# A selective-scan block with a mixture of experts on 8 cores: rows of C stored ahead of the spread B, the last C product in two parts, small work in another order

## The chip, the cores and the metric

The kernel runs on the 8 cores of one Trainium2 chip, one program on all of them with different data. The time is device microseconds of the slowest core. The engines are TensorE (PE; its weight loads are listed apart as PEld), VectorE (DVE), ScalarE (ACT), GpSimd (POOL) and SyncE (SP), which here issues every DMA.

## What is computed

Each of the 4 x 1024 tokens (128 wide) passes a Mamba block and then a block of experts. With everything shortened:

```python
xn = rmsnorm(layernorm(x)) * norm_scale
u, z = split(xn @ in_proj_w + in_proj_b)
u = silu(conv1d(u))                            # causal, 4 taps
dt = clip(softplus((u @ dt_in_w + ...) @ dt_out_w + ...), 0.001, 0.1)
b, c = tanh(u @ b_proj_w + ...), tanh(u @ c_proj_w + ...)
# for each of 16 states s and 256 channels:
h[t] = exp(dt[t] * a[s]) * h[t-1] + dt[t] * u[t] * b[t, s]
y[t] = sum over s of h[t] * c[t, s]  +  u[t] * d
x1 = x + layernorm(x0 + (y * silu(z)) @ out_proj_w + ...)
xt = layernorm(x1)                             # then: top 2 of 8 experts
out = x1 + layernorm(sum over e of weight[e] * (relu(xt @ W1[e]) @ W2[e]))
```

## The kernel before, in words

A core owns 512 tokens of one sequence and also gets the 512 tokens before them. Channels (256, in two halves of 128, `H = 2`) lie on the partitions during the scan; tokens lie on the partitions in the layer norms and the experts.

The program has four stretches.

1. **Start (to about 30 us).** Norms, projections and convolution of the tokens before. SP stores the 16 rows of B in DRAM (`b_rows`, L415) and reads them back spread over all partitions into `b_bc` (L422), in the groups of states that `GROUPS` (L81) names.
2. **Shares (about 30 to 64 us).** For each state, what the tokens before leave in the scan is one weighted sum, so no scan is needed for them: POOL (and DVE, for half of every second state) makes `db = dtu * b` (L516, L519, L1129), ACT the exponentials (L671), DVE product and sum (L1143). The projections of the own tokens run between these as pieces. B's rows of the own tokens are stored and spread in the same way (the loop `for c in range(2)`, L412), and after that loop SP stores the rows of C (`c_rows`, L428), waits for it, and spreads four of them to the tile `trow` (L432) for POOL.
3. **Scans (about 64 to 112 us).** The own tokens are cut into 384 and 128 (`SUB`, index j). Step n = 16 j + s does state s of part j: ACT makes the decays (L658), POOL `db` (L548), DVE scans (L1160), and the states are multiplied by C: `times_c`, on DVE (L1173), or on POOL for states 2, 5, 8 and 11 (`POOL_C`, L532). PE spreads the rows of C from `c3` with one-hot matrices (`spread_c`, L845) and sums the products into PSUM by transposing matmuls with accumulation (`sum_y` calls `add_to_y`; all transposes have line L755). When the 16 products of the first part are in, ACT copies the sum `Y` from PSUM in two instructions, 512 and 256 columns (`take_y`, L683, into `trow`), PE transposes it back, DVE multiplies by silu(z) (`times_z`, L1180), PE projects (`project_out`, L883), DVE adds the input and takes statistics (`add_x0`, L1188, L1191), POOL raises to the power -0.5 (`rstd`, L459), DVE scales and adds (`add_x`, L993, tile `xc`), PE transposes, ACT copies (`take_xn1T`, L688, L691) and the experts begin.
4. **Experts (about 112 us to the end).** For each of 8 experts PE multiplies by W1 (`expert_in`, L912, into `HT`), ACT applies relu (L709, L713), PE multiplies by W2 (`expert_out`, L924, into four banks of `G` and `CB`), DVE weighs and adds (`mix`, L1264 and L1266, tile `acc`). Expert work of the first 384 tokens overlaps the scans of the last 128, whose own experts come last. Then `stats_o` (L955, L962, L966), `rstd` (L459), and `finish`: on POOL for the first 384 tokens (three L466, then the add L471), on DVE for the last 128 (L986, L993). SP stores each part of the result (L439).

Each engine runs its own list in order. What stands between the steps of the scans is set by the table `WHEN` (L390): each piece has a due time for j = 0 and one for j = 1, in steps from n = 16, and `run` calls those that are due after each step, sorted by time. Times of 16 and more come after the last step. On DVE a step of the loop is: scan n, then the C product of n - 1, then the pieces. POOL has its own short table: powers, and `finish`. An expert's product may overwrite its bank only once the mix four before it is done (`mixed`).

## Time and profile before

| What | us |
|---|---|
| median of 3 runs (lowest, highest) | 154.96 (154.18, 159.13) |
| the profiled execution, its own time | 155.23 |
| its span, slowest core (core 3) | 153.7 |
| spans of the other cores | 151.7 to 153.1 |
| DVE busy, share of the span | 130.6, 85% |
| PE busy | 110.5, 72% |
| POOL busy | 93.4, 61% |
| ACT busy | 90.5, 59% |

The span runs from the first to the last instruction of a core. Busy shares are means over stretches with different limits, so each stretch has to be read by itself, and since the time is that of the slowest of 8 cores, more than one core.

### The profile page before, as it was taken

The page shows a single profiled execution, that of the slowest core. Times are in us where ns is not written, and L with a number is a line of the kernel's source. Part 1 is how long each engine was busy: PE and PEld are TensorE (multiplying, and loading weights), DVE is VectorE, ACT ScalarE, POOL GpSimd, SP SyncE. Part 2 cuts the span into 40 slices and gives each one's busy share as a digit, 9 for nine tenths or more (in the row PEclk, how much of TensorE's full clock was granted, in tenths as well). Part 3 has the DMA queues.
Part 4 walks back from the last instruction along what each step waited for, and adds up shares of the span by engine and source line. Part 5 has one row for each costly group of instructions (what it writes and reads, how often), then busy time and mean ns, then how long its engine had stood idle before and what let it go on. Part 6 is the DMA issues. An engine that isn't in the chain of part 4 may idle for free.

```text
span 153.7 us, 2616 instructions; the slowest of 8 cores (151.7 to 153.7 us)
## 1 busy us (share of the span) xinstructions
PE 110.5 (72%) x481; PEld 68.8 (45%) x481; DVE 130.6 (85%) x310; ACT 90.5 (59%) x220; POOL 93.4 (61%) x89
## 2 busy tenths in 40 slices
PE   5989889974693063117383957797979999999870
PEld 1333333320320020006163654696458778879760
DVE  2598967889999899999899999996798989487852
ACT  3038458395999977864738756527348973323310
POOL 4309230299999995999899999999403000030281
PEclk9999999999555555555577555569999999999996
DMA  3740007999990799829000049640000000000002
GB/s 75 130 166 0 2 9 102 303 313 290 299 330 20 181 309 309 281 51 164 11 2 0 0 39 65 79 96 2 2 0 0 0 6 0 0 0 4 0 4 68
DMA packets 6396, 14.27 MB, mean 93 GB/s; under 512 B 438, under 2 KB 4534, under 8 KB 5356
## 3 DMA queue, kind: packets, MB, share of 16 engines
...
q8 instruction: 4, 0.07, 0.2%
...
## 4 chain that ended last, share of the span: by engine, by line
PE 32%; issue 23%; DVE 19%; ACT 13%; POOL 9%; DVEq 1%; POOLq 1%; ACTq 0%
PE Y L755 8%; PE HT L912 7%; PE G L924 6%; POOL db L548 5%; ACT Y L671 3%; DVE db L1143 3%; DVE hs L1160 2%; POOL hc L532 2%; PE HT L813 2%; PE Y L765 2%; ACT G L671 2%; ACT CB L671 2%; PE CB L924 1%; PE G L799 1%; DVE acc L1266 1%
## 5 line engine op out<-in xcount | busy, mean ns | idle before, releaser
L755 PE MATMUL Y<-fw,hc 128*128 128x128 f32 x128 | 27.0, 363 | 13.2 <-POOL hc L532 9.8
L548 POOL TENSOR_TENSOR db<-dtu,b_bc 128x768 f32<-128x768 f32 x16 | 28.9, 1841 | 1.9 <-DVE dtu L1108 1.9
L755 PEld LDWEIGHTS Y<-fw,hc 128*128 128x128 f32 x128 | 21.9, 192 | 17.9 <-issue 16.6
L519 POOL TENSOR_TENSOR db<-dtu,b_bc 128x1024 f32<-128x1024 f32 x8 | 18.8, 2355 | 0.0
L912 PE MATMUL HT<-xn1T,w_sb 128*128 128x384 f32 (+1 forms) x64 | 16.7, 383 | 0.3 <-ACT xn1T L691 0.3
L516 POOL TENSOR_TENSOR db<-dtu,b_bc 128x512 f32<-128x512 f32 x8 | 10.1, 1266 | 7.9 <-DMA b_bc<-b_rows 7.9
L1160 DVE TENSOR_TENSOR_SCAN hs<-G,db 128x770 f32<-128x770 f32 x8 | 14.0, 1747 | 0.8 <-POOL hc L532 0.8
L1160 DVE TENSOR_TENSOR_SCAN hs<-HT,db 128x770 f32<-128x770 f32 x8 | 14.0, 1749 | 0.3 <-POOL hc L532 0.3
L459 POOL TENSOR_TENSOR rs_r<-rs_r,neg_half 128x3 f32<-128x3 f32 (+1 forms) x2 | 1.8, 918 | 19.8 <-DVE rs_r L966 19.8
L924 PE MATMUL G<-w_sb,hT 128*128 128x128 f32 x96 | 13.0, 279 | 0.7 <-DVE acc L1264 0.7
L713 ACT ACTIVATE hT<-HT 128x384 f32<-128x384 f32 x16 | 7.9, 491 | 9.0 <-PE HT L912 8.8
L671 ACT ACTIVATE Y<-early,rw 128x512 f32<-128x512 f32 x16 | 10.5, 684 | 3.7 <-DVE early L1092 2.9
L736 ACT ACTIVATE carry<-hs 128x2 f32<-128x2 f32 x16 | 3.3, 204 | 15.0 <-DVE hs L1160 15.0
L924 PEld LDWEIGHTS G<-w_sb,hT 128*128 128x128 f32 x96 | 11.6, 191 | 1.0 <-issue 0.9
L1143 DVE SCALAR_TENSOR_TENSOR db<-Y,db 128x512 f32<-128x512 f32 x16 | 10.6, 689 | 1.6 <-POOL db L516 1.0
L548 POOL TENSOR_TENSOR db_last<-dtu,b_bc 128x256 f32<-128x256 f32 x16 | 11.0, 743 | 0.0
L912 PEld LDWEIGHTS HT<-xn1T,w_sb 128*128 128x128 f32 x64 | 9.7, 191 | 2.6 <-issue 0.5
L658 ACT ACTIVATE HT<-dt,rw 128x384 f32<-128x384 f32 (+1 forms) x22 | 10.5, 510 | 0.0
L834 PE MATMUL G<-xnT,fw 128*128 128x512 f32 x4 | 4.1, 1133 | 7.5 <-DVE zs L1117 7.5
L1160 DVE TENSOR_TENSOR_SCAN hs<-early,db_last 128x258 f32<-128x258 f32 x13 | 9.0, 689 | 0.6 <-ACT early L658 0.5
L658 ACT ACTIVATE early<-dt,rw 128x128 f32<-128x128 f32 x26 | 8.9, 393 | 0.0
L658 ACT ACTIVATE G<-dt,rw 128x384 f32<-128x384 f32 x16 | 8.6, 564 | 0.0
...
## 6 DMA issues: line engine op xcount, KB each, us to landing
...
```

Source lines behind the costliest of these rows:

```text
L516: last = gp.tensor_tensor(half(big(db, s), 0), half(dtu[BEFORE], 0), b_bc[:, s * T:(s + 1) * T], ALU.mult)
L519: last = gp.tensor_tensor(halves(big(db, s)), halves(dtu[BEFORE][:, :]), b_bc[:, s * T:(s + 1) * T].unsqueeze(1).to_broadcast([P, H, T]), ...
L548: gp.tensor_tensor(halves(flat_db(n))[:, :, 1:], of_sub(dtu[OWN], j), part(b_bc[:, s * T:(s + 1) * T], j).unsqueeze(1).to_broadcast([P, H, ...
L658: last = ac.activation(halves(flat_decay(n))[:, h, 1:], part(half(dt, h), j), ACT.Exp, scale=rest("a_log", h * states + s, 1))
L671: ac.activation(reach(s, h), later[:, h * (T + 1):h * (T + 1) + T], ACT.Exp, scale=rest("a_log", h * states + s, 1)).then_inc(reach_done, 1)
L713: ac.activation(hT[n % 2][:, k * SUB[j]:(k + 1) * SUB[j]], hidden(j, e, k), ACT.Relu).then_inc(relu_done, 1)
L755: return mm(dst, src, first("ident"), start=start, stop=stop, is_transpose=True)
L834: mm(z_at[h], first("win", inner + h * P, P), xnT_tokens(OWN), start=True, stop=False)
L912: mm(hidden(j, e, k), w1_sb[:, e * d_ff + k * P:e * d_ff + (k + 1) * P], xn1T[j][:, :], start=True, stop=True).then_inc(w1_done, 1)
L924: last = mm(tile(EO[n % len(EO)], t), tile(hT[n % 2][:, k * SUB[j]:(k + 1) * SUB[j]], t), w2_sb[:, (e * FH + k) * P:(e * FH + k + 1) * P], ...
L1143: last = ve.scalar_tensor_tensor(half(big(db, s), h), reach(s, h), 1.0, half(big(db, s), h), ALU.mult, ALU.mult, accum_out=carry[:, s * H ...
L1160: ve.tensor_tensor_scan(flat_hs(n), flat_decay(n), flat_db(n), 0.0, ALU.mult, ALU.add).then_inc(scan_done, 1)
```

## The change

Six edits, none of which changes what is computed:

- the first group of two states in `GROUPS` becomes two groups of one state;
- SP stores the rows of C right behind the rows of B of the own tokens, and no longer behind the last group of `b_bc`;
- the C product of the last state of the first 384 tokens (n = 15) is made in two instructions, of 2 x 256 and 2 x 128 elements; PE waits for the first alone (`hc_first`), and signals ACT (`y_bank`) when the first 256 tokens are summed, so that the first copy of `take_y` doesn't wait for the last two transposes;
- on DVE, in steps 18 and 19 the pieces run ahead of the C product (`PIECES_FIRST`);
- for the last tokens, mixes 0 and 1 go ahead of the statistics of the first tokens' output (`stats_o` from 17.35 to 17.91, `complete` of the last tokens from 17.9 to 17.95), and PE's and ACT's last `expert_in` and `relu` go one place sooner (`EXPERTS_LAST`);
- the output of the first 384 tokens is normalised by ACT (`norm_out`, Identity with scale and bias from tiles) and not by POOL, which makes the bias (`shift` = -mean x rstd) in two small instructions and then does the last add as before.

```diff
-    GROUPS = ((0, 2), (2, 4), (4, 8), (8, 12), (12, 16))
+    GROUPS = ((0, 1), (1, 2), (2, 4), (4, 8), (8, 12), (12, 16))
+    BANK_TOKENS = T // H
...
-        EXPERTS_LAST = [17.02] + [17.4 + 0.2 * e for e in range(1, n_exp)]
+        EXPERTS_LAST = [17.02] + [17.4 + 0.2 * e for e in range(1, n_exp - 1)] + [17.25 + 0.2 * (n_exp - 1)]
-            "keep_clock": (2.5, 2.7), "complete": (17.15, 17.9),
+            "keep_clock": (2.5, 2.7), "complete": (17.15, 17.95),
-            "stats_o": (17.35, 20), "rstd_o": (17.4, 20), "finish": (17.5, 20)}
+            "stats_o": (17.91, 20), "rstd_o": (17.4, 20), "finish": (17.5, 20)}
@@ sync
                 sp.dma_start(b_rows[c], bcT[c][B_AT:B_AT + states, :]).then_inc(b_stored[c], 16)
+                if c == OWN:
+                    sp.dma_start(c_rows, bcT[OWN][C_AT:C_AT + states, :]).then_inc(c_stored, 16)
                 sp.wait_ge(b_stored[c], 16)
...
-            sp.dma_start(c_rows, bcT[OWN][C_AT:C_AT + states, :]).then_inc(c_stored, 16)
             sp.wait_ge(c_stored, 16)
@@ gpsimd, finish(j), j = 0
                     pool.wait_ge(rstd_done["o"], j + 1)
-                    for t in range(ST[j]):
-                        last = gp.tensor_scalar(tile(acc[j], t), tile(acc[j], t), mv["o"][j][:, 2 * t:2 * t + 1],
-                                                rs["o"][j][:, t:t + 1], ALU.subtract, ALU.mult)
-                    last.then_inc(o_normed, 1)
-                    pool.wait_ge(o_normed, j + 1)
+                    means = mv["o"][j][:, :].rearrange("p (t k) -> p t k", k=2)[:, :, 0]
+                    gp.tensor_tensor(shift[:, :], means, rs["o"][j][:, 0:ST[j]], ALU.mult).then_inc(shift_ready, 1)
+                    pool.wait_ge(shift_ready, 1)
+                    gp.tensor_scalar(shift[:, :], shift[:, :], -1.0, 1.0, ALU.mult, ALU.mult).then_inc(shift_ready, 1)
+                    pool.wait_ge(o_normed, ST[j])
                     pool.wait_ge(full_ready, j + 1)
@@ scalar
             def take_y(j):
-                act.wait_ge(ysum_done, states * (j + 1) + j + 1)
                 for a in range(0, SW[j], T):
+                    if j == 0 and a == 0:
+                        act.wait_ge(y_bank, 1)
+                    else:
+                        act.wait_ge(ysum_done, states * (j + 1) + j + 1)
...
+            def norm_out(j):
+                if j == 0:
+                    act.wait_ge(shift_ready, 2)
+                    for t in range(ST[j]):
+                        ac.activation(tile(acc[j], t), tile(acc[j], t), ACT.Identity, bias=shift[:, t:t + 1],
+                                      scale=rs["o"][j][:, t:t + 1]).then_inc(o_normed, 1)
...
-            pieces += [(*WHEN["take_y"], take_y), (*WHEN["take_xn1T"], take_xn1T), (*WHEN["exp_logits"], exp_logits)]
+            pieces += [(*WHEN["take_y"], take_y), (*WHEN["take_xn1T"], take_xn1T), (*WHEN["exp_logits"], exp_logits), (18.9, LAST + 2, norm_out)]
@@ tensor
-            def add_to_y(j, src, begin, end):
+            def add_to_y(j, src, begin, end, last_product=False):
                 for t in range(ST[j]):
+                    if last_product and t * P == BANK_TOKENS:
+                        last.then_inc(y_bank, 1)
+                        wait_product(pe, states * (j + 1) - 1)
...
             def sum_y(n):
                 j, s = divmod(n, states)
-                wait_product(pe, n)
+                in_two = n == states - 1
+                if in_two:
+                    pe.wait_ge(hc_first, 1)
+                else:
+                    wait_product(pe, n)
@@ vector, times_c(n)
+                if n == states - 1:
+                    ve.tensor_tensor(halves(product(n))[:, :, 0:BANK_TOKENS], halves(flat_hs(n))[:, :, 1:1 + BANK_TOKENS],
+                                     c_of(n)[:, 0:BANK_TOKENS].unsqueeze(1).to_broadcast([P, H, BANK_TOKENS]),
+                                     ALU.mult).then_inc(hc_first, 1)
+                    ve.tensor_tensor(halves(product(n))[:, :, BANK_TOKENS:], halves(flat_hs(n))[:, :, 1 + BANK_TOKENS:],
+                                     c_of(n)[:, BANK_TOKENS:].unsqueeze(1).to_broadcast([P, H, SUB[j] - BANK_TOKENS]),
+                                     ALU.mult).then_inc(hc_done, 1)
+                    return
@@ vector, the loop over n
+            PIECES_FIRST = (states + 2, states + 3)
...
                 scan(n)
+                if n in PIECES_FIRST:
+                    run(pieces, s, s + 1)
                 if n and n != states and n - 1 not in POOL_C:
                     times_c(n - 1)
-                if j:
+                if j and n not in PIECES_FIRST:
                     run(pieces, s, s + 1)
```

DVE's list around steps 17 to 20, before (`hs` is a scan, `hc` a C product, `r0` and `st_r0` to `rs_r0` are add_x0, `xc0` is add_x):

```order
L1160 SCALAR_TENSOR_TENSOR hs<-HT,db_last 128x258
L1173 TENSOR_TENSOR hc<-hs,CB 128x256
L1188 TENSOR_TENSOR r0<-Y,x0b 128x128
L1188 TENSOR_TENSOR r0<-G,x0b 128x128
L1191 BN_STATS st_r0<-r0 128x6
L1188 TENSOR_TENSOR r0<-G,x0b 128x128
L1191 BN_STATS st_r0<-r0 128x6 x2
L962 BN_AGGR mv_r0<-st_r0 128x2 x3
L966 TENSOR_SCALAR rs_r0<-mv_r0 128x3
L1160 SCALAR_TENSOR_TENSOR hs<-early,db_last 128x258
L1173 TENSOR_TENSOR hc<-hs,G 128x256
L993 SCALAR_TENSOR_TENSOR xc0<-r0,rs_r0,xt1 128x128 x3
```

The same place on DVE now:

```order
L1181 SCALAR_TENSOR_TENSOR hs<-HT,db_last 128x258
L1217 TENSOR_TENSOR r0<-Y,x0b 128x128
L1217 TENSOR_TENSOR r0<-G,x0b 128x128
L1220 BN_STATS st_r0<-r0 128x6
L1217 TENSOR_TENSOR r0<-G,x0b 128x128
L1220 BN_STATS st_r0<-r0 128x6 x2
L983 BN_AGGR mv_r0<-st_r0 128x2 x3
L987 TENSOR_SCALAR rs_r0<-mv_r0 128x3
L1202 TENSOR_TENSOR hc<-hs,CB 128x256
L1181 SCALAR_TENSOR_TENSOR hs<-early,db_last 128x258
L1014 SCALAR_TENSOR_TENSOR xc0<-r0,rs_r0,xt1 128x128 x3
L1202 TENSOR_TENSOR hc<-hs,G 128x256
```

The product of step 17 (`hc<-hs,CB`) has moved from ahead of add_x0 to behind it, and that of step 18 (`hc<-hs,G`) from ahead of `xc0` to behind it; between `rs_r0` and `xc0` there stand one product and one scan in both.

DVE's list from the last mix of the first tokens on (`acc0` first, `acc1` last tokens; `st_o0` to `rs_o0` are the statistics of the first), before:

```order
L1266 SCALAR_TENSOR_TENSOR acc0<-CB,comb0,acc0 128x128 x3
L955 BN_STATS st_o0<-acc0 128x6 x3
L962 BN_AGGR mv_o0<-st_o0 128x2 x3
L966 TENSOR_SCALAR rs_o0<-mv_o0 128x3
L1264 TENSOR_SCALAR acc1<-G,comb1 128x128
L1207 TENSOR_SCALAR r1<-xc1,mv_x1 128x128
L1266 SCALAR_TENSOR_TENSOR acc1<-G,comb1,acc1 128x128 x2
L1266 SCALAR_TENSOR_TENSOR acc1<-CB,comb1,acc1 128x128
```

The same place on DVE now:

```order
L1295 SCALAR_TENSOR_TENSOR acc0<-CB,comb0,acc0 128x128 x3
L1293 TENSOR_SCALAR acc1<-G,comb1 128x128
L1295 SCALAR_TENSOR_TENSOR acc1<-G,comb1,acc1 128x128
L976 BN_STATS st_o0<-acc0 128x6 x3
L983 BN_AGGR mv_o0<-st_o0 128x2 x3
L987 TENSOR_SCALAR rs_o0<-mv_o0 128x3
L1236 TENSOR_SCALAR r1<-xc1,mv_x1 128x128
L1295 SCALAR_TENSOR_TENSOR acc1<-G,comb1,acc1 128x128
L1295 SCALAR_TENSOR_TENSOR acc1<-CB,comb1,acc1 128x128
```

Two mixes of `acc1` have moved ahead of the three rows of statistics; the eight mixes of `acc1` are the same.

PE's last rows (`HT<-xn1T1` is expert_in, the others expert_out), before:

```order
L924 MATMUL G<-w2_sb,hT0 128x128 x2
L912 MATMUL HT<-xn1T1,w1_sb 128x128 x2
L924 MATMUL G<-w2_sb,hT1 128x128 x2
L912 MATMUL HT<-xn1T1,w1_sb 128x128 x2
L924 MATMUL G<-w2_sb,hT0 128x128 x2
L924 MATMUL CB<-w2_sb,hT1 128x128 x2
```

The same rows of PE now:

```order
L933 MATMUL HT<-xn1T1,w1_sb 128x128 x2
L945 MATMUL G<-w2_sb,hT0 128x128 x2
L933 MATMUL HT<-xn1T1,w1_sb 128x128 x4
L945 MATMUL G<-w2_sb,hT1 128x128 x2
L945 MATMUL G<-w2_sb,hT0 128x128 x2
L945 MATMUL CB<-w2_sb,hT1 128x128 x2
```

The last expert_in has moved ahead of one expert_out, so that it follows the one before it (x4).

## Rows read from the trace of the kernel before

**Rows 1.** Span and mean granted TensorE clock, by core.

```profile
core 4: 153.1 us, clock 0.796
```

**Rows 2.** Core 3, stretches: us; busy PE, PEld, DVE, ACT, POOL; clock; DMA.

```profile
31.20:64.70 33.50, 15.74 (x24) 4.33 (x22) 32.87 (x85) 29.14 (x52) 31.62 (x18) 0.60 0.86 254
113.40:138.40 25.00, 24.95 (x159) 19.83 (x159) 20.65 (x66) 14.95 (x47) 2.70 (x5) 1.00 0.00 1
```

**Rows 3.** Core 3, timeline, first shares: start, us, engine, line, instruction, idle before.

```profile
29.71 1.26 POOL L516 TENSOR_TENSOR db<-dtu,b_bc 128x512 f32<-128x512 f32 x1 [7.93 <-DMA b_bc<-b_rows]
...
31.15 0.69 DVE L1143 SCALAR_TENSOR_TENSOR db<-Y,db 128x512 f32<-128x512 f32 x1 [0.97 <-POOL db L516]
```

**Rows 4.** Core 7, timeline, the same place.

```profile
27.49 1.58 POOL L516 TENSOR_TENSOR db<-dtu,b_bc 128x512 f32<-128x512 f32 x1 [6.03 <-DVE dtu L1101]
```

**Rows 5.** Core 3, timeline, POOL and DVE at the first C product on POOL.

```profile
61.09 12.79 POOL L548 TENSOR_TENSOR db<-dtu,b_bc 128x768 f32<-128x768 f32 x7 [1.88 <-DVE dtu L1108]
...
74.44 1.68 POOL L532 TENSOR_TENSOR hc<-hs,trow 128x768 f32<-128x768 f32 x1 [0.56 <-DMA trow<-c_rows]
...
76.29 1.76 DVE L1160 TENSOR_TENSOR_SCAN hs<-G,db 128x770 f32<-128x770 f32 x1 [0.66 <-POOL hc L532]
```

**Rows 6.** Core 7, timeline, from the last C product summed to xc.

```profile
101.78 0.84 PE L755 MATMUL Y<-fw,hc 128*128 128x128 f32 x6
...
102.72 0.87 ACT L683 ACTIVATE trow<-Y 128x512 f32<-128x512 f32 x2 [1.84 <-PE Y L755]
...
105.58 0.40 DVE L1173 TENSOR_TENSOR hc<-hs,CB 128x256 f32<-128x256 f32 x1
...
105.90 0.28 DVE L1188 TENSOR_TENSOR r<-Y,x0b 128x128 f32<-128x128 f32 x1
...
108.25 0.70 DVE L1160 TENSOR_TENSOR_SCAN hs<-early,db_last 128x258 f32<-128x258 f32 x1
108.32 1.28 POOL L459 TENSOR_TENSOR rs_r<-rs_r,neg_half 128x3 f32<-128x3 f32 x1 [1.92 <-DVE rs_r L966]
...
109.72 0.88 DVE L993 SCALAR_TENSOR_TENSOR xc<-r,rs_r,xt 128x128 f32<-128x128 f32 x3 [0.46 <-POOL rs_r L459]
```

**Rows 7.** Core 4, timeline, the same sum on PE.

```profile
102.47 1.49 PE L755 MATMUL Y<-fw,hc 128*128 128x128 f32 x6
```

**Rows 8.** Core 3, timeline, the power of the statistics of y.

```profile
117.04 0.90 POOL L459 TENSOR_TENSOR rs_y<-rs_y,neg_half 128x3 f32<-128x3 f32 x1
...
117.14 0.69 DVE L1160 TENSOR_TENSOR_SCAN hs<-early,db_last 128x258 f32<-128x258 f32 x1
```

**Rows 9.** Core 3, timeline, the end.

```profile
143.64 0.68 DVE L955 BATCH_NORM_STATS2 st_o<-acc 128x6 f32<-128x128 f32 x3
...
145.15 0.86 POOL L459 TENSOR_TENSOR rs_o<-rs_o,neg_half 128x3 f32<-128x3 f32 x1 [6.91 <-DVE rs_o L966]
...
145.51 0.68 PE L924 MATMUL G<-w_sb,hT 128*128 128x128 f32 x4 [0.70 <-DVE acc L1264]
...
146.20 2.35 POOL L466 TENSOR_SCALAR acc<-acc,mv_o,rs_o 128x128 f32<-128x128 f32 x3 [0.19 <-POOL rs_o L459]
...
148.76 0.99 POOL L471 TENSOR_TENSOR acc<-acc,r 128x384 f32<-128x384 f32 x1 [0.21 <-POOL acc L466]
149.17 0.35 DVE L1266 SCALAR_TENSOR_TENSOR acc<-CB,comb,acc 128x128 f32<-128x128 f32 x1 [0.58 <-PE CB L924]
...
150.60 0.56 POOL L459 TENSOR_TENSOR rs_o<-rs_o,neg_half 128x1 f32<-128x1 f32 x1 [0.85 <-DVE rs_o L966]
151.40 0.35 DVE L993 SCALAR_TENSOR_TENSOR acc<-acc,rs_o,r 128x128 f32<-128x128 f32 x1 [0.70 <-POOL rs_o L459]
```

**Rows 10.** Core 3, POOL by shape: xcount, busy us, mean ns, idle before.

```profile
L453 POOL TENSOR_SCALAR rs_y<-mv_y 128x3 f32<-128x3 f32 x1 | 0.5, 495 | 4.9 <-DVE mv_y L962 4.9
L455 POOL TENSOR_SCALAR rs_x<-mv_x 128x4 f32<-128x4 f32 x2 | 0.4, 193 | 3.3 <-DVE mv_x L962 3.2
```

**Rows 11.** Core 3, the same view, ACT.

```profile
L626 ACT ACTIVATE hc<-hs,fw 128x512 f32<-128x512 f32 x1 | 0.8, 812 | 0.1
```

6 lines of the change are left out of this document (4 added, 2 removed).

## The prediction

> **What bounds the kernel now.** I read the view by core first, because the time is that of the slowest core. Core 3 is slowest (span 153.7) and core 4 is close behind [rows 1], so a gain that core 3 alone has can move the time by 0.6 at most. Then the chain of waits and the busy times by stretch. From 31 to 65 us DVE is full (32.87 of 33.50), and in the expert stretch PE is (24.95 of 25.00, at full clock) [rows 2]: whatever lets a full engine begin sooner arrives at its other end undiminished. Between such stretches one piece of work waits for the next, and there the timeline is read instruction by instruction. Two full timelines, of core 3 and of core 7, show that they do the same and differ in three places only: the first shares, the first C product on POOL, and PE's clock near 100 us.
>
> **First shares (groups of one state).** In core 3 POOL begins at 29.71, when the spread rows of B land, and DVE is idle 0.97 for it [rows 3]. Core 7 waits for DVE's dtu and not for the DMA [rows 4]; so do cores 1, 2 and 4, while 0, 5 and 6 wait for the DMA as core 3 does. A first transfer of 256 KB in place of 512 KB should land sooner. Bounds: nothing (transfers behind it share the same 16 engines) to 0.9 (DVE's idle time less a start). I take 0.6 for core 3 and 0 for core 4. The second state's rows are needed only after POOL's first product, which hides their extra issue on SP.
>
> **Rows of C sooner.** In core 3 POOL's first C product waits 0.56 for its rows, and DVE's next scan 0.66 for POOL [rows 5]. SP stored C only after the last group of B, and then waited for the store. With the store issued some 20 us before, this wait goes: 0.56 in core 3. POOL is back to back from there to the last scans, so it is carried. In the 7 other cores there was no such wait: 0. On SP's queue one small store now stands ahead of the wait for B's rows, which is waited for anyway, and everything behind it is as it was. The four rows of C travel beside the last group of B, which POOL needs 15 us later.
>
> **C product in two parts.** PE does not really start sooner: the one-hot spread for step 17 stands ahead of the sum and still waits for the whole product. What is gained is that ACT's first copy follows 4 of 6 transposes. In core 7 the six take 0.84 and ACT starts when they end [rows 6]: 2/6 of 0.84 is 0.28. In core 4 the same six take 1.49, as TensorE's clock there is at 1.2 GHz and not 2.4 [rows 7]: 0.50. The second DVE instruction adds its start, 0 to 0.1, I take 0.05. ACT's second copy is not late, since the first takes over 0.5. Net 0.23 in cores 3 and 7, 0.45 in core 4.
>
> **Pieces ahead of the products in steps 18 and 19.** The C product of step 17 started at 105.58 and add_x0 at 105.90 [rows 6]: its 0.32 leaves the path. PE's projections keep pace, each tile being ready just before DVE's add. The product now lies beside POOL's power, as does the scan of step 19, and that of step 18 comes after xc. The power took 1.28, and xc came 0.12 after its end [rows 6]. It began 0.07 after a scan that reads two SBUF tiles; the same power of three columns took 0.90 for y and 0.86 for the output [rows 8, 9], and in both cases no such scan had just begun. With the product (whose C is in PSUM) first, the power should take 0.86 to 0.90, and the scan, begun 0.3 later, ends in time: 0.31 + 0.86 + 0.12 after rs_r, against 0.31 + 1.28 + 0.12. Bounds 0 and 0.42, I take 0.40. PE's 14 matmuls on zeros end before the first transpose of xc even so, by about 0.2. Queued behind the delayed product of step 18 is PE's sum of it, and then the first expert_in; the product is ready about 0.3 after the last xc, before ACT has copied the transposes. DVE itself gains only 0.6 of it, but later it waits for ACT, which follows PE.
>
> The Trainium skill (SBUF — State Buffer, "SBUF: two separate sides") says that GpSimd and a VectorE instruction with two SBUF inputs exclude each other, and whichever starts first holds the port for the whole instruction. The long power of [rows 6] agrees; the scan of [rows 8], which ran its usual 0.69 inside the power, does not. By the rule in full, the power would now block the scan; that is the fourth case below.
>
> Sum of the middle: 0.23 + 0.32 + 0.40 = 0.95 (core 3), 0.45 + 0.32 + 0.40 = 1.17 (core 4). PE is full from there to 138.4 [rows 2], so all of it arrives.
>
> **The end** (in core 3's times before, leaving out what is gained ahead). PE stood idle 0.70 until DVE's first mix of the last tokens [rows 9]. With two mixes ahead of the statistics, that wait goes, and with the last expert_in ahead of one expert_out the last expert_out starts near 147.4 and the last mix near 148.2 instead of 149.17. DVE could then ask for the last power 1.43 later, as before (149.17 to 150.60), at 149.6. But POOL must first finish the first tokens. Its power there moves back by the two mixes, some 0.54 (the two follow each other in 0.73, less 0.19 that the statistics waited for the mix before them): 145.69 instead of 145.15. It ends at 146.55, and 0.19 later comes `shift`. Two small POOL instructions: like ones took 0.193 and 0.495 [rows 10]; the long one began within a scan from SBUF. Here DVE is at mixes, which read the expert from PSUM, so I take 0.2 each, and 0.14 between: done at 147.28. Then three ACT instructions with scale and bias from tiles: one of 512 columns took 0.81 [rows 11], so one of 128 takes about 0.5 and each further one 0.35: 1.2, and with two hand-overs of 0.1 POOL's add starts at 148.7. It takes 0.99 [rows 9], until 149.7, and the last power starts at 149.72 against 150.60: 0.88 gained. With 0.5 for each small instruction the add ends at 150.3: 0.28 gained. ACT's relus are all done by 147.1, so nothing of the experts is queued behind the normalising; what is queued behind POOL's wait for it is just that last power. The identity needs no other table: the ACT list already has it. The first output DMA is issued as before and the last one 0.9 sooner, so they overlap more: 0 to 0.2, I take 0.08. The end gives 0.8, bounds 0.1 and 1.0.
>
> **Sum.** Core 3: 0.6 + 0.56 + 0.95 + 0.8 = 2.9, to 150.8. Core 4: 1.17 + 0.8 = 2.0, to 151.1. The others, at least 0.8 below core 3 before, gain 1.75 or more and stay below. The slowest is then core 4, 2.6 below 153.7. The execution took 155.23, so 1.53 lie around the span: 152.6. This execution was 0.27 above the median; as chance can put the low clock or a late DMA on any core, I leave that as margin and say 152.6, 1.5% below 154.96.
>
> **The rivals.**
> 1. POOL's tail becomes the bound. For: the last power is behind `shift`, ACT and the add, with 0.1 us of slack; against: small POOL instructions of 0.2. Price 0.6 of the end's 0.88; if the first power stays at 1.28 as well, 0.4 more. Time 153.2 to 153.6.
> 2. The start gives nothing: the 256 KB land as late as the 512 KB. Core 3 then ends at 151.4 and is slowest: 152.9. It is within the forecast's own range.
> 3. More is gained. The low clock of core 4 at 102 us cost 0.65 in one sum alone [rows 6, 7], and the sum before it ran the same. If PE, fed sooner, stays at full clock there, core 4 ends near 150.2 and the next core decides: 151.9, and with the low end of the runs before 151.4. Against: the low stretch came in two of eight cores with identical order, so it comes and goes by itself.
> 4. By the lock of the skill's page: the power goes first (0.31 + 0.86), and the scan of 0.70 then holds up xc until 1.87 after rs_r, against 1.71 before. The middle gives 0.56 less than I take: 153.2. Against it is the scan of [rows 8].
> 5. Slower. PE's clock falls to 1.2 GHz in the expert stretch, where PE is full. The six transposes at either level cost 1.49 and 0.84, so each us of such work becomes 1.77. A low stretch that covers 3.4 us of work takes back the 2.6 (from there it is slower), and one of 8 us costs 6.2: 158.8. Against: all cores were at full clock from 105 us, the 14 matmuls on zeros ahead of it stay, and PE's idle time before the experts gets shorter.
>
> **How the numbers follow.** Forecast (with 2 in its range) 0.52 for 152.6, own range 151.9 to 153.2; rival 1 0.18; rival 3 0.18; rival 4 0.08; rival 5 0.04. From 151.3 to 154.2 leaves out about 2 in 10, on both sides. A measurement of this kernel can tell about 2% from no change, that is 3.1 us. Faster than that, under 151.86, takes rival 3 and the edge of the forecast: 0.21. Slower by over 2% is most of rival 5: 0.03. The rest, 0.76, is within.
>
> **What would show it.** Right if: POOL's first share in all cores waits for DVE's dtu; the first C product on POOL waits for no DMA; ACT's first copy starts about 0.25 (0.5 at low clock) before the transposes end; rs_r's power takes under 0.95 and xc starts 1.3 after rs_r's last DVE instruction; the last mix is about 1.0 nearer to the start of PE's last stretch; the last power starts right behind POOL's add. Wrong if: the power is still 1.28, or the scan beside it starts late; `shift` takes 0.5 twice; the granted clock is under 1 between 105 and 145; the slowest core's end follows from another place than these.

## The result, and the profile after

| | before | changed |
|---|---|---|
| median of 6 runs of each on one chip, us | 154.57 | 152.88 |
| the profiled execution, its own time | 155.23 | 152.85 |
| its span, slowest core | 153.7 (core 3) | 151.3 (core 5) |
| spans of the other cores | 151.7 to 153.1 | 150.2 to 150.9 |
| slowest core: DVE, PE, POOL, ACT busy | 130.6, 110.5, 93.4, 90.5 | 130.5, 107.9, 91.0, 91.6 |

The ratio is 0.990, 95% interval 0.986 to 0.994: faster by 1.0%, clear of noise. The forecast was 152.6, with 151.3 to 154.2 around it. In some executions of nearly every kernel (two of the six before, one of the six after, many of the later ones) one die or both ran at a granted clock near 0.73 and the execution took some 5 to 8 us longer, so times and cores above 0.78 are compared with each other wherever there are any, and by them alone the medians here are 154.18 and 152.85.

The views again, now of the changed kernel. Its lines stand 4 lower on SP and POOL, up to 29 lower on DVE. First the view by core: the slowest is neither core 3 nor core 4.

```profile
core 3: 150.3 us, clock 0.790
core 4: 150.2 us, clock 0.827
core 5: 151.3 us, clock 0.823
```

Core 5, timeline, the first shares: start, us, engine, line, instruction, idle before.

```profile
27.54 0.69 DVE L1122 TENSOR_TENSOR dtu<-dt,early 128x512 f32<-128x512 f32 x1
...
29.00 1.27 POOL L520 TENSOR_TENSOR db<-dtu,b_bc 128x512 f32<-128x512 f32 x1 [6.66 <-DMA b_bc<-b_rows]
...
30.66 0.68 DVE L1164 SCALAR_TENSOR_TENSOR db<-Y,db 128x512 f32<-128x512 f32 x1
...
31.03 2.36 POOL L523 TENSOR_TENSOR db<-dtu,b_bc 128x1024 f32<-128x1024 f32 x1 [0.76 <-DMA b_bc<-b_rows]
```

POOL still waits for the DMA here, but DVE's first share (L1164) has no idle time in front of it any more, where core 3 before had 0.97 [rows 3]. It comes 3.12 behind dtu, in core 5 as in all others.

Core 3, timeline, from the last C product of the first tokens to xc.

```profile
100.38 0.68 DVE L1195 TENSOR_TENSOR hc<-hs,CB 128x512 f32<-128x512 f32 x1
...
100.98 0.41 DVE L1198 TENSOR_TENSOR hc<-hs,CB 128x256 f32<-128x256 f32 x1
...
101.72 0.82 PE L769 MATMUL Y<-fw,hc 128*128 128x128 f32 x6
102.43 0.87 ACT L690 ACTIVATE trow<-Y 128x512 f32<-128x512 f32 x2 [1.72 <-PE Y L769]
...
105.29 0.27 DVE L1217 TENSOR_TENSOR r<-Y,x0b 128x128 f32<-128x128 f32 x1
...
106.73 0.31 DVE L983 BATCH_NORM_AGGREGATE mv_r<-st_r 128x2 f32<-128x6 f32 x3
107.52 0.17 DVE L987 TENSOR_SCALAR rs_r<-mv_r 128x3 f32<-128x3 f32 x1 [0.48 <-DVE mv_r L983]
107.76 0.42 DVE L1202 TENSOR_TENSOR hc<-hs,CB 128x256 f32<-128x256 f32 x1
107.83 0.86 POOL L463 TENSOR_TENSOR rs_r<-rs_r,neg_half 128x3 f32<-128x3 f32 x1 [1.61 <-DVE rs_r L987]
108.10 0.69 DVE L1181 TENSOR_TENSOR_SCAN hs<-early,db_last 128x258 f32<-128x258 f32 x1
...
108.81 0.88 DVE L1014 SCALAR_TENSOR_TENSOR xc<-r,rs_r,xt 128x128 f32<-128x128 f32 x3
```

Against core 7 before [rows 6]: the copy starts 0.11 before the transposes end and not 0.10 after them, add_x0 comes 2.86 behind the copy instead of 3.18, the power takes 0.86 instead of 1.28, and the scan beside it runs its 0.69. New is the hole of 0.48 ahead of the rs_r addition, "for DVE" itself: DVE waits there for nothing but its own last aggregation, which has ended.

Core 3, timeline, the last logits and the end.

```profile
135.90 0.17 DVE L1247 COPY lg<-Y 128x8 f32<-128x8 f32 x1 [0.65 <-PE Y L916]
...
142.90 0.86 POOL L463 TENSOR_TENSOR rs_o<-rs_o,neg_half 128x3 f32<-128x3 f32 x1 [7.43 <-DVE rs_o L987]
...
143.69 0.35 DVE L1295 SCALAR_TENSOR_TENSOR acc<-CB,comb,acc 128x128 f32<-128x128 f32 x1 [0.46 <-DVE acc L1295]
143.90 0.19 POOL L470 TENSOR_TENSOR shift<-mv_o,rs_o 128x3 f32<-128x3 f32 x1
...
144.25 0.19 POOL L472 TENSOR_SCALAR shift<-shift 128x3 f32<-128x3 f32 x1 [0.16 <-POOL shift L470]
144.25 0.38 ACT L723 ACTIVATE hT<-HT 128x256 f32<-128x256 f32 x1 [0.84 <-PE G L945]
144.53 1.26 ACT L705 ACTIVATE acc<-acc,shift,rs_o 128x128 f32<-128x128 f32 x3
...
144.93 0.68 PE L945 MATMUL CB<-w_sb,hT 128*128 128x128 f32 x4 [0.58 <-ACT hT L723]
145.78 0.35 DVE L1295 SCALAR_TENSOR_TENSOR acc<-CB,comb,acc 128x128 f32<-128x128 f32 x1 [0.38 <-PE CB L945]
146.01 0.99 POOL L475 TENSOR_TENSOR acc<-acc,r 128x384 f32<-128x384 f32 x1 [1.57 <-ACT acc L705]
...
147.22 0.55 POOL L463 TENSOR_TENSOR rs_o<-rs_o,neg_half 128x1 f32<-128x1 f32 x1 [0.22 <-DVE rs_o L987]
148.01 0.35 DVE L1014 SCALAR_TENSOR_TENSOR acc<-acc,rs_o,r 128x128 f32<-128x128 f32 x1 [0.69 <-POOL rs_o L463]
```

From the last logits (135.90) the last mix is now 9.88 away; in core 3 before it was 10.48 (149.17 in [rows 9], and the logits in the row below). That is 0.60, not 1.0. PE's last product waits 0.58 for ACT's last relu (the 144.25 row of ACT). And the last power waits 0.22 for DVE: POOL's add is done by then. Core 3 before, timeline, its last logits:

```profile
138.69 0.17 DVE L1218 COPY lg<-Y 128x8 f32<-128x8 f32 x1 [0.65 <-PE Y L895]
```

These steps are the same in every core of a kernel to within 0.02 us, so each kernel can be put into one line. The exception is the first column: it gives the usual value, and cores whose granted clock was low at that place took longer (up to 4.76 in the changed kernel, 4.96 and 5.87 in cores 3 and 4 before). Times in us, from start to start, from the timelines of cores above 0.78; "scan 15" is the last scan of the first tokens, "logits" the copy of the last tokens' logits (L1247); the last column is the mean span over all such cores in all runs, with its standard error.

```
                     scan 15   copy of y  add_x0   xc to    logits to  logits to   mean span
                     to copy   to add_x0  to xc    logits   last mix   last DVE    of a core
before               4.68      3.18       3.82     27.10    10.48      12.71       152.2 (0.06)
changed              4.53      2.86       3.52     27.10     9.87      12.10       150.60 (0.05)
e4_scan_first        4.53      2.86       3.71     27.09     9.88      12.11       150.9 (0.1)
e5_best              4.53      2.86       3.15     27.10     9.60      12.03       150.24 (0.05)
e6_power_beside_scan 4.53      3.18       3.85     27.10     9.88      12.10       151.31 (0.05)
e7_norm_on_pool      4.53      2.86       3.52     27.10     9.87      12.33       150.88 (0.07)
e8_product_in_one    4.68      2.86       3.40     27.08     9.87      12.09       150.55 (0.06)
e9_groups_of_two     4.53      2.86       3.50     27.10     9.87      12.10       150.7 (0.1)
e10_rows_of_c_late   4.53      2.86       3.52     27.10     9.88      12.10       150.75 (0.07)
e11_old_end          4.53      2.86       3.50     27.10    10.76      12.98       151.52 (0.05)
e12_best_again       4.53      2.86       3.15     27.10     9.60      11.83       150.02 (0.05)
```

Before to changed: 0.15 + 0.32 + 0.30 + 0 + 0.61 = 1.38 in every core; the spans differ by 1.6, and the rest lies in the first shares.

### The profile page after: what moved, and what is told of

Same layout as the page of the kernel before. It is cut to its first block, busy times and chain, and to the rows that moved or that the text cites. A ratio compares the mean times of both kernels' runs of the same rounds, so it can differ in the third digit from the quotient of the medians.

```text
span 151.3 us, 2627 instructions; the slowest of 8 cores (150.2 to 151.3 us)
## 1 busy us (share of the span) xinstructions
PE 107.9 (71%) x481; PEld 65.4 (43%) x481; DVE 130.5 (86%) x311; ACT 91.6 (61%) x223; POOL 91.0 (60%) x88
## 4 chain that ended last, share of the span: by engine, by line
PE 31%; issue 23%; POOL 20%; DVE 15%; ACT 5%; DMA 2%; POOLq 1%; DVEq 1%; ACTq 0%; SPq 0%
PE HT L933 9%; POOL db L552 8%; PE G L945 7%; POOL db_last L552 4%; DVE db L1164 3%; PE Y L769 3%; PE CB L945 3%; POOL db L523 3%; PE HT L819 2%; PE HT L827 2%; POOL hc L536 2%; DVE hs L1181 2%; POOL db L520 2%; DMA gates<-tap_line 2%; PE G L813 1%
## 5 line engine op out<-in xcount | busy, mean ns | idle before, releaser
L769 PE MATMUL Y<-fw,hc 128*128 128x128 f32 x128 | 24.0, 330 | 12.6 <-POOL hc L536 9.2
L769 PEld LDWEIGHTS Y<-fw,hc 128*128 128x128 f32 x128 | 19.0, 173 | 17.4 <-issue 16.2
L1164 DVE SCALAR_TENSOR_TENSOR db<-Y,db 128x512 f32<-128x512 f32 x16 | 10.6, 688 | 0.6 <-ACT Y L675 0.5
```

The costliest lines, as they stand in the source:

```text
L769: return mm(dst, src, first("ident"), start=start, stop=stop, is_transpose=True)
L1164: last = ve.scalar_tensor_tensor(half(big(db, s), h), reach(s, h), 1.0, half(big(db, s), h), ALU.mult, ALU.mult, accum_out=carry[:, s * H ...
```

## The experiments

**Instructions that start late with nothing to wait for.** In the trace of the changed kernel three instructions start late although the wait ahead of them is over: the rs_r addition, the mix with acc<-CB (143.69 above) and the last relu. Counted with the waits from 0 they are numbers 443 and 699 of DVE and 443 of ACT, and 699 - 443 is 256. Theory A: an engine stalls wherever its list passes such a place. Theory B: the stall belongs to the instruction. The first two kernels shift the lists by waits that are satisfied long before, put where the engine idles.

```diff
+            for _ in range(5):
+                act.wait_ge(warm_ready, 1)
             act.wait_ge(first_loaded, 16)
             ac.activation(wplain[:, :], first("win", 0, P), ACT.Copy, scale=first("nscale")).then_inc(wplain_ready, 1)
```

> The changed kernel with five more semaphore waits of ScalarE, long satisfied, ahead of its wait for the first weights, where it idles for over 4 us: nothing is computed otherwise, but everything behind stands five places later in ScalarE's list. In the changed kernel the last relu of the last token tile, instruction 443 of ScalarE (counted from 0, waits included), starts 0.34 us after its last wait where its sisters take 0.06, and PE's last expert product waits 0.58 us for it. Theory A (an engine stalls for 0.2 to 0.4 us at fixed places of its list, 256 instructions apart: 443 and 699 of VectorE, 443 of ScalarE): the stall moves to what was number 438, a wait in which ScalarE waits 0.43 us for PE anyway, so it vanishes; the last relu starts 0.06 after its wait, the last mix comes 0.25 to 0.3 nearer to the last logits (9.87 us now, 9.6 expected), the core's span is 0.2 to 0.3 us shorter, the time 152.6 where the changed kernel has 152.9. Theory B (the stall belongs to this relu: the memory it reads or writes is taken, or its data come late): it stays at 0.3 us, and so does the last mix at 9.87.

```diff
+            for _ in range(17):
+                dve.wait_ge(ones_ready, 1)
             stats_x(BEFORE)
```

> The changed kernel with 17 more satisfied waits of VectorE ahead of its first statistics, where it idles 1.8 us for x (17 waits of 0.07 us fit). Instruction 443 of VectorE is then the wait behind the first scan of step 18 (0.68 us long), and 699 the wait ahead of the output statistics of the first tokens. Theory A (stalls at fixed places of the list): the gap of 0.42 us ahead of the rs_r addition (L987) falls to 0.05, and add_x0's first instruction to the rs_r power takes 2.2 us instead of 2.55; the gap of 0.40 us ahead of the mix with acc<-CB (number 699 now) is gone too, but 0.3 to 0.4 us turn up ahead of the bn_stats of the output of the first tokens, so the last mix gains nothing: the last logits come 0.35 us sooner, the last mix stays near 9.87 us behind them, span 0.35 us shorter, 152.5 us. Theory B (the stalls belong to these instructions): both gaps stay at 0.42 and 0.40, and the time at 152.9. Theory C (VectorE is held for some other cause there, say waits for PE that end at the same moment): the gap goes but the power starts no sooner.

All eight cores of both profiled executions were at 0.70 to 0.74, so the two are read against each other: each is the other's control. Core 3 of each, timeline, first with ACT shifted (L989, L725), then with DVE shifted (L987, L723):

```profile
108.70 0.17 DVE L989 TENSOR_SCALAR rs_r<-mv_r 128x3 f32<-128x3 f32 x1 [0.46 <-DVE mv_r L985]
...
150.94 0.38 ACT L725 ACTIVATE hT<-HT 128x256 f32<-128x256 f32 x1 [0.74 <-PE G L947]
```

```profile
108.31 0.17 DVE L987 TENSOR_SCALAR rs_r<-mv_r 128x3 f32<-128x3 f32 x1
...
151.18 0.38 ACT L723 ACTIVATE hT<-HT 128x256 f32<-128x256 f32 x1 [1.02 <-PE G L945]
```

The last relu came 9.23 behind the last logits with ACT shifted and 9.51 without, the last mix 10.83 against 11.11: 0.28 each, as A says. The rs_r addition came 2.14 behind add_x0 with DVE shifted and 2.50 without: 0.36, as A says. The first tokens' rs_o power was 0.20 later in the second kernel (7.18 against 6.99), where the stall of number 699 had been sent. B falls. The times that were expected (152.6 and 152.5) could not be tested: the medians were 159.86 and 159.73.

The third kernel has both shifts and 43 more waits of DVE behind scans in the middle.

```diff
+            MORE_WAITS = {states + k: 5 if k < 14 else 3 for k in range(6, 15)}
...
                 scan(n)
+                for _ in range(MORE_WAITS.get(n, 0)):
+                    dve.wait_ge(ones_ready, 1)
```

> The changed kernel with both shifts of the two kernels before, and 43 more satisfied waits of VectorE behind the scans of steps 22 to 30, five or three behind each, under scans of 0.5 to 0.68 us. Number 699 is then the wait for the last logits, where VectorE waits 0.58 us for PE. Theory A: no stall stands on the path any more: rs_r power 2.2 us after add_x0 (2.55 now), last mix 9.3 to 9.5 us behind the last logits (9.87 now), span 0.7 to 0.9 us shorter, 152.1 us; so the change with its stalls hidden gives about the 2.6 us that were forecast. If the 43 waits are not hidden behind the scans, the stretch from xc to the last logits grows from 27.1. Theory B: as the changed kernel, 152.9 or slower by the waits.

In its two cores above 0.78: add_x0 to xc 3.15 (as expected), last mix at 9.59 (expected 9.3 to 9.5, so that missed), but xc to the last logits 27.43, so 0.33 of the 0.37 was lost again. The likely reason is that the waits were not hidden: satisfied waits follow each other on DVE every 0.07, so by my estimate a step of 0.92 (scan and product) has room for about 13 instructions, and 5 more fill it. The next kernel tests it. The last mix gained the relu's 0.28 and nothing for DVE's own stall at number 699: in the cores at 0.73 it came at 10.83, as in the first kernel, which still has that stall, since the mixes there wait for PE in any case.

**The same without the waits in the middle.**

> The changed kernel with the two shifts that worked, and without the 43 waits in the middle: five satisfied waits of ScalarE and 17 of VectorE, all near the start where both idle. Theory A as the two kernels before have left it: add_x0 to xc 3.15 us instead of 3.52 (no stall at the rs_r addition), xc to the last logits 27.10 as in both kernels, since the engines were full behind it, last relu 0.28 us sooner and last mix 9.59 us behind the last logits instead of 9.87, last instruction of VectorE 11.82 behind them instead of 12.10. The stall at number 699 moves ahead of the output statistics of the first tokens and costs nothing. Sum 0.65 us less than the changed kernel: span of the slowest core 150.6, time 152.2, ratio to the kernel before 0.985. Rival (something else behind xc comes in time anyway, since with the 43 waits the 0.37 was lost again by the last logits): xc to the last logits 27.4, sum 0.3 us, time 152.55, ratio 0.987.

Each step is in the table: 3.15, 27.10, 9.60. The 27.10 says that all that xc gains arrives in these cores, and that the 0.33 had been the price of the 43 waits. One number missed: the last DVE instruction came at 12.03, not 11.82. The stall of number 699, now ahead of the first tokens' output statistics, does cost: shift, ACT's three and POOL's add are 0.20 later, and the last power waits for that add. Its one execution with all cores above 0.78 took 152.51, where 152.2 had been expected.

In the cores at 0.70 to 0.74, whose granted clock was 0.81 from 105 to 145 us and not 1.00, the gain does not arrive: add_x0 to xc and xc to the last logits are 3.79 and 31.72 with the stall at the addition (ACT shifted) and 3.43 and 32.07 without it (DVE shifted, and cores 2 and 3 of this kernel), 35.5 in sum in all of them. What bounds that stretch at the lower clock stays open; the relu's 0.28 does arrive there.

**The last version** sends number 699 to the wait for the last logits, where DVE idles 0.65, with waits put into real holes.

```diff
             def times_z(j):
+                for _ in range(30 * j):
+                    dve.wait_ge(ones_ready, 1)
                 dve.wait_ge(zs2_ready, H)
...
             def add_x0(j):
+                for _ in range(13 * j):
+                    dve.wait_ge(ones_ready, 1)
                 dve.wait_ge(x0b_ready, 1)
```

> The changed kernel with the five waits of ScalarE and 17 of VectorE as before, and 43 more of VectorE where it idles: 30 ahead of the gating product of the last tokens (1.5 us idle there, behind three mixes of 0.86) and 13 ahead of the last tokens' add_x0 (0.54 idle behind 0.86 of mixes). Its instruction 699 is then the wait for the last logits (0.65 us idle). Expected by what the runs before showed: add_x0 to xc 3.15, xc to the last logits 27.10, rs_o power at 6.99 instead of 7.19, last power no longer behind POOL's add (11.04), last VectorE instruction 11.82 behind the last logits: 0.22 us less than with 22 waits alone, 0.65 less than the changed kernel; mean span of undisturbed cores 150.0, time 152.2, ratio to the kernel before 0.984. Rival (the waits are not hidden): 27.3 or more to the last logits and no gain over the kernel with 22.

Median 152.09 (151.90 to 152.14; expected 152.2), ratio to the kernel before 0.983, interval 0.980 to 0.986. All steps as expected (3.15, 27.10, 9.60, 11.83; mean span 150.02). Core 3 of it, timeline, the rs_r addition and the end:

```profile
108.08 0.17 DVE L989 TENSOR_SCALAR rs_r<-mv_r 128x3 f32<-128x3 f32 x1
108.33 0.42 DVE L1206 TENSOR_TENSOR hc<-hs,CB 128x256 f32<-128x256 f32 x1
108.39 0.86 POOL L463 TENSOR_TENSOR rs_r<-rs_r,neg_half 128x3 f32<-128x3 f32 x1 [1.22 <-DVE rs_r L989]
...
144.54 0.38 ACT L725 ACTIVATE hT<-HT 128x256 f32<-128x256 f32 x1 [0.56 <-PE G L947]
...
145.21 0.68 PE L947 MATMUL CB<-w_sb,hT 128*128 128x128 f32 x4 [0.31 <-DVE acc L1303]
146.07 0.35 DVE L1303 SCALAR_TENSOR_TENSOR acc<-CB,comb,acc 128x128 f32<-128x128 f32 x1 [0.45 <-PE CB L947]
...
146.57 0.99 POOL L475 TENSOR_TENSOR acc<-acc,r 128x384 f32<-128x384 f32 x1 [1.56 <-ACT acc L707]
...
147.52 0.55 POOL L463 TENSOR_TENSOR rs_o<-rs_o,neg_half 128x1 f32<-128x1 f32 x1
```

The addition has no hole, and the last power starts as POOL's add ends (no idle), which was the forecast's picture of the end. The table shows how far the numbered instructions start behind the start of the one ahead of them, from their records. Other instructions of the same kind are due about 0.06 behind a wait, 0.10 behind an aggregation, and a satisfied wait of DVE about 0.04 behind an instruction; the same wait ahead of the statistics comes at 0.39 in e5_best as number 699 and at 0.04 in e12_best_again as number 742. ACT's wait ahead of a relu comes at 0.39 or later in any case, so its number 443 shows nothing in the last two kernels, and cost nothing there.

```
core 3 (core 5 of e5)  DVE 443                     DVE 699                     ACT 443
before                 BN_AGGR mv_r, 0.38 behind 442   wait, 0.39 behind 698       end of the list
changed                rs_r addition, 0.44         mix acc<-CB, 0.42           last relu, 0.34
e8_product_in_one      wait of product 17, 0.39    wait of mix 4, 0.39         last relu, 0.34
e11_old_end            rs_r addition, 0.42         mix acc<-CB, 0.42           last relu, 0.34
e5_best                wait under a scan, 0.29     wait of statistics, 0.39    wait, no later than others
e12_best_again         wait under a scan, 0.29     wait for logits, hidden     wait, no later than others
```

**Where the power stands.** Two kernels change only which pieces go ahead of the C products.

```diff
-            PIECES_FIRST = (states + 2, states + 3)
+            PIECES_FIRST = (states + 2,)
```

> The changed kernel with only step 18's pieces ahead of the product of C (add_x0), and the pieces of step 19 (the rs_r addition and what POOL's power waits for) behind the product of step 18 again. The power then runs beside the scan of step 20, as in the kernel before. My account: the power takes 1.28 us instead of 0.86, xc follows 1.7 us after rs_r's last VectorE instruction instead of 1.3, and the whole rest is 0.4 us later plus the product of C ahead of it (0.42): add_x0 to xc 0.4 to 0.8 us longer, time 153.3 to 153.6. VectorE's list has the same length but the rs_r addition stands five places later, so the stall at number 443 falls on a wait ahead of the product instead. Rival (the power's time comes from what else runs then, not from the scan): power stays at 0.86. Rival (the stall was the price of the new order and its gain the power, so both go): xc comes within 0.1 us of where it is now.

I had misread the order: the rs_r addition belongs to add_x0, so it stayed where it was, and the power still ran beside the product, in 0.86. Only xc moved behind the product of step 18: 0.19 more to xc and, with 27.09 behind it, all the way; the mean span rose by 0.3, with 0.1 of error, and the time expected (153.3 to 153.6) was not tested, as no execution had all cores above 0.78. So the second half of PIECES_FIRST is worth 0.19 by itself. The right test is the other half:

```diff
-            PIECES_FIRST = (states + 2, states + 3)
+            PIECES_FIRST = (states + 3,)
```

> The changed kernel with the pieces of step 18 behind the product of C of step 17 again, and those of step 19 ahead of theirs: VectorE's order is then scan 18, product 17, add_x0 with the rs_r addition, scan 19, xc. The power thus starts beside the start of a scan, as in the kernel before, and nothing stands between scan and xc. (The run with only step 18's pieces ahead did not test this: its power still started beside the product, took 0.86, and only xc came 0.21 us later, behind the product.) My account (the scan that starts just ahead of the power makes it 1.28 us long): power 1.28, xc 1.40 behind its start, add_x0 0.32 later behind the take of y (3.18), add_x0 to xc 3.6 to 3.8, time 153.4. Rival (where the power starts makes no difference and its 1.28 came from some other neighbour of the kernel before): power 0.86, xc 1.0 behind its start, time 153.1.

Its core 3, timeline:

```profile
108.57 0.17 DVE L987 TENSOR_SCALAR rs_r<-mv_r 128x3 f32<-128x3 f32 x1
108.81 0.70 DVE L1181 TENSOR_TENSOR_SCAN hs<-early,db_last 128x258 f32<-128x258 f32 x1
108.88 1.28 POOL L463 TENSOR_TENSOR rs_r<-rs_r,neg_half 128x3 f32<-128x3 f32 x1 [1.81 <-DVE rs_r L987]
...
110.28 0.88 DVE L1014 SCALAR_TENSOR_TENSOR xc<-r,rs_r,xt 128x128 f32<-128x128 f32 x3 [0.77 <-POOL rs_r L463]
```

Begun 0.07 behind a scan the power takes 1.28, and 0.86 with a scan that begins 0.27 behind it: 0.42 for the neighbour that was there first. add_x0 was at 3.18 again. Its two executions with all cores above 0.78 took 153.26 and 153.31 (expected 153.4), mean span 0.71 above the changed kernel's; the table's steps sum to 0.65.

**The end.**

```diff
-                    means = mv["o"][j][:, :].rearrange("p (t k) -> p t k", k=2)[:, :, 0]
-                    gp.tensor_tensor(shift[:, :], means, rs["o"][j][:, 0:ST[j]], ALU.mult).then_inc(shift_ready, 1)
...
+                    for t in range(ST[j]):
+                        last = gp.tensor_scalar(tile(acc[j], t), tile(acc[j], t), mv["o"][j][:, 2 * t:2 * t + 1],
+                                                rs["o"][j][:, t:t + 1], ALU.subtract, ALU.mult)
```

> The changed kernel with the output of the first tokens normalised on GpSimd again (three instructions of 2.35 us together instead of two shifts of 0.19 and three of ScalarE). My account: POOL's chain from the rs_o power at 6.99 us behind the last logits is then 0.86 + 0.18 + 2.35 + 0.02 + 0.99 with its waits, so the last power starts near 11.6 behind them instead of 11.31, and the last VectorE instruction at 12.4 instead of 12.10: 0.28 us slower, 153.2 us. Rival (the normalising hid entirely, only the earlier mixes gave time): last power at 11.31, no difference. Rival (POOL on the three 128x128 tiles takes more beside VectorE's mixes): over 0.5 us.

```profile
144.07 2.35 POOL L470 TENSOR_SCALAR acc<-acc,mv_o,rs_o 128x128 f32<-128x128 f32 x3 [0.19 <-POOL rs_o L463]
146.63 0.99 POOL L475 TENSOR_TENSOR acc<-acc,r 128x384 f32<-128x384 f32 x1 [0.21 <-POOL acc L470]
147.58 0.56 POOL L463 TENSOR_TENSOR rs_o<-rs_o,neg_half 128x1 f32<-128x1 f32 x1
```

(Core 3, timeline, POOL.) The last power stands right behind the add, 11.54 behind the logits instead of 11.31, and the last DVE instruction is 0.23 later. So the work given to ACT is worth 0.23 beside the rest of the change, where 0.28 had been expected; with the stalls gone I estimate 0.5 (the last power at 11.04, as in e12, against 11.54). The mean span rose by 0.28; the one execution with all cores above 0.78 took 152.55, not the 153.2 expected.

```diff
-        EXPERTS_LAST = [17.02] + [17.4 + 0.2 * e for e in range(1, n_exp - 1)] + [17.25 + 0.2 * (n_exp - 1)]
+        EXPERTS_LAST = [17.02] + [17.4 + 0.2 * e for e in range(1, n_exp)]
...
-            "stats_o": (17.91, 20), "rstd_o": (17.4, 20), "finish": (17.5, 20)}
+            "stats_o": (17.35, 20), "rstd_o": (17.4, 20), "finish": (17.5, 20)}
```

> The changed kernel with the old order at the end (output statistics of the first tokens ahead of the last tokens' first mixes, last expert's first matmul behind the sixth expert's second), but the output still normalised on ScalarE. ScalarE's list is the changed kernel's, so the last relu is still its instruction 443. My account: rs_o power 6.47 us behind the last logits (6.99 now), last mix 10.48 as in the kernel before if the 0.28 us stall of the last relu is hidden there, 10.76 if it is not (theory A says not: in the kernel before the last relu was number 442 and had no stall), last VectorE instruction 2.22 behind the last mix. Rival (the relu's stall comes from the new order of the matmuls): relu without a stall, last mix 10.48. Time 153.5 to 153.8 against 152.9.

Last mix at 10.76, last DVE instruction 2.22 behind it (12.98): theory A to the hundredth, and the relu's stall is not a matter of the matmuls' order. Time 153.71, ratio to the kernel before 0.994 (0.991 to 0.996). The order of the end is thus worth 0.88 with the normalising on ACT. The stall costs 0.27 in both kernels: it is what puts this one at 12.98 where the kernel before had 12.71.

**The product in two parts.**

```diff
-                in_two = n == states - 1
+                in_two = False
...
-                if n == states - 1:
+                if False:
```

> The changed kernel with the last product of C of the first tokens in one instruction again, and ScalarE's first copy of y behind the whole sum. My account: from VectorE's product to the first copy of y 0.16 us more (9.05 us instead of 8.89 from the start of POOL's last share to the copy), and all behind that as much later: 0.15 to 0.25 us, 153.05 us. Instruction numbers on VectorE fall by some two or three, so that the stall at number 443 falls on a wait or the scan behind the rs_r addition: then add_x0 to the power would take 2.2 us instead of 2.55, a gain of up to 0.36 that has nothing to do with the product. Theory B (no such stall by number) keeps 2.55.

Scan 15 to the copy: 4.68 instead of 4.53, the 0.15 expected. And DVE's number 443 moved to a wait of the next product (table above), so rs_r is not late, the power starts at 1.86 + 0.31, and xc, now behind a late product, is still 0.12 sooner. The kernel with this edit undone is as fast as the changed one (mean spans 150.55 and 150.60; its executions above 0.78 took 152.36 and 152.37, not the 153.05 expected): what the edit gained was lost again by moving a stall onto the path.

**The first shares and the rows of C.**

```diff
-    GROUPS = ((0, 1), (1, 2), (2, 4), (4, 8), (8, 12), (12, 16))
+    GROUPS = ((0, 2), (2, 4), (4, 8), (8, 12), (12, 16))
```

> The changed kernel with the first two states of B spread in one DMA of 512 KB again instead of two of 256 KB. My account: nothing changes behind the first shares (last product 4.53 before the copy of y, x0 to xc 3.52, 27.10, last mix 9.87). What changes is when POOL's first share starts: by the landing of 7.8 us instead of 6.0 in the cores where that is late, near 29.1 to 29.8 us of the span in three or four cores (27.2 to 27.8 where not), and there VectorE's product for the own block (dtu) comes 0.4 to 0.9 us later. Expected: at least two cores with POOL's first share behind 28.7, and undisturbed cores' mean span 0.2 to 0.3 us more than the changed kernel's 150.6; slowest core 0.3 to 0.8 more, time 153.2 to 153.6. Rival (the first landing varies from run to run by which core gets its data first, and the size matters little): as many late cores as in the changed kernel (one of eight), no difference.

Core 4, timeline, as the worst core:

```profile
29.12 1.27 POOL L520 TENSOR_TENSOR db<-dtu,b_bc 128x512 f32<-128x512 f32 x1 [7.52 <-DMA b_bc<-b_rows]
...
30.56 0.69 DVE L1164 SCALAR_TENSOR_TENSOR db<-Y,db 128x512 f32<-128x512 f32 x1 [0.55 <-POOL db L520]
```

Four cores of eight had POOL's first share at 28.67 or later, as before, against one in the changed kernel. But what counts is from DVE's first dtu to its own-block dtu: 31.93 to 31.98 in 92 of the 96 cores of the twelve traces with the first state alone (also where POOL waited; the other four, at 0.72, took 32.8 and waited for ACT on the way, not for rows of B), 32.18 to 32.62 in four cores before, and 32.19 and 32.20 in two of this kernel. So the price of the late rows is 0.25 to 0.69, in some cores; core 3 before had the 0.69. The executions above 0.78 took 152.32, 152.69 and 154.04, where I expected 153.2 to 153.6, and the mean span rose by 0.14 (with 0.11 of error) where I expected 0.2 to 0.3: with late rows a core loses less than I thought, and not each time. In the time of this kernel the edit can't be seen; it is seen in the cores.

```diff
-                if c == OWN:
-                    sp.dma_start(c_rows, bcT[OWN][C_AT:C_AT + states, :]).then_inc(c_stored, 16)
...
+            sp.dma_start(c_rows, bcT[OWN][C_AT:C_AT + states, :]).then_inc(c_stored, 16)
             sp.wait_ge(c_stored, 16)
```

> The changed kernel with the store of the rows of C behind all spreads of B again. My account: in most cores POOL's C products wait for nothing new (37.96 us from the first of POOL's products in the own block to the scan of step 15), in one of eight, as core 3 of the kernel before, 0.59 us more (38.55); mean span as the changed kernel's 150.6, time 152.9 or up to 0.5 more if the core with the wait is the slowest. Rival (that wait of core 3 had been a chance of one execution): 37.95 in all cores.

One core of eight, core 7, waited; the others did not.

```profile
73.67 1.68 POOL L535 TENSOR_TENSOR hc<-hs,trow 128x768 f32<-128x768 f32 x1 [0.41 <-DMA trow<-c_rows]
```

Its way from the first own product to scan 15 took 38.43 and not 37.95, 0.48 more, and its span of 151.3 was the longest of the eight. The executions above 0.78 took 152.81 and 153.33 (expected 152.9 to 153.4). With the rows late the wait was there in 2 of 16 cores (38.55 and 38.43), with the rows sooner in none of the 96 of twelve traces.

## Why the prediction was right, and where not

The time (152.85 of the profiled execution, 152.88 as a median, against 152.6) came out well inside the range, and from the places that were named, but not all sizes were right, and that it came within 0.3 is in part luck (last item below). The sizes, in the order of the forecast:

- **First shares**, 0.6 in core 3: measured 0.69 for that core (32.62 against 31.93). The condition that I gave, that POOL would wait for DVE's dtu in all cores, did not hold (cores 1 and 5 waited for the DMA), and it was not needed: DVE has 3.12 from dtu to its share, which covers a share of POOL that starts late by up to 0.8 (none was lost at 0.63 in core 5, and 0.06 at 0.91 in core 6 of e9). Rival 2 is refuted: in all 96 cores of the twelve traces DVE's first share comes 3.12 behind dtu, and before and in e9 it came later in eight of sixteen.
- **Rows of C**, 0.56 in core 3 and 0 elsewhere: 0.59, shown by undoing it.
- **Product in two parts**, 0.23: measured 0.15. I had divided 0.84 by 6, but PE issues these transposes every 0.109 and the last takes 0.27; two fewer are 0.22, and DVE's second instruction costs 0.07 rather than 0.05. The copy starts 0.11 before the transposes end, not the 0.25 that was to show it. At the lower clock they come every 0.213: two are 0.43, and there the copy came 5.44 behind scan 15, in one core each of four later kernels, against 5.87 in core 4 before (forecast 0.45).
- **add_x0 ahead**, 0.32: 0.32.
- **The power beside the product**, 0.40: the power and its hand-over gave 0.42 (1.71 to 1.28 or 1.29 from the addition to xc), and the reason was the scan, shown by e6. But add_x0 to xc gained only 0.30. The step that failed is that everything between add_x0 and rs_r would stay as it was: DVE's stall had stood on an aggregation there before, with 0.25 exposed, and now stands on the addition with 0.37.
- **The fourth rival** (the scan would be blocked by the power) is refuted: 0.69 as ever, xc 1.29 behind rs_r.
- **All of it arrives**: 27.10 from xc to the last logits in every kernel whose DVE was not loaded with waits, whether xc came at 3.15 or at 3.85, in cores above 0.78. At the lower clock nothing of it arrives (35.5 in sum, as above), which the forecast did not foresee.
- **The end**, 0.8 (0.88 less 0.08 for the DMAs): measured 0.61, and nothing from the DMAs (2.3 us from the last DVE instruction to the end of the span in both). The order gives 0.88 (e11 against the changed kernel: 12.98 to 12.10; before against e12, with the normalising moved too: 12.71 to 11.83), so that size was right. What failed is "ACT's relus are all done by 147.1, so nothing of the experts is queued behind": the last relu itself was late by 0.28 from a stall of ACT, one place further down the list than before, since take_y got one more wait. That I had not thought of at all. Rival 1, POOL's tail as the bound, did not occur: the two small instructions took 0.19 each, and POOL was done 0.2 before DVE asked.
- **Rivals 3 and 5** (more gained; slower by the clock): no core had the low clock through the whole sum (4.52 to 4.76 from scan 15 to the copy), so core 4 ended at 150.2, as rival 3 had it; but the next core ended at 151.3, so the time was not 151.9. In four later kernels one core had the low clock there again, so it comes by chance. From 105 to 145 us the granted clock was 1.00 in all eight cores: rival 5 did not occur.
- **Which core is slowest**: neither 3 nor 4 but 5. Its dtu stood at 27.54, the others' at 26.35 to 26.98; before it had been the latest too, at 27.47. The forecast's 1.75 would have brought core 5 from 152.9 to 151.1, level with core 4. It gained 1.55: the common steps gave 0.37 less than forecast, and its first shares 0.24 that the forecast had given to core 3 alone. So the sum for the core that was named was off by 0.9 (151.1 against 150.2), and another core stood near the same end: that part of the agreement is luck.

Leaving out what single cores had, the forecast was 0.23 + 0.32 + 0.40 + 0.8 = 1.75 us for every core, and 1.38 was measured: short by 0.08 at the product, 0.10 at the rs_r addition and 0.19 at the end. The last two are stalls. With them in holes (e12) the same steps give 0.15 + 0.32 + 0.67 + 0.88 = 2.02, the mean spans stand 2.2 apart (152.2 and 150.02), and the medians of the executions above 0.78 on that chip 2.40 (154.49 and 152.09).
